# Expert gates spread by transfers instead of matmuls, and the PSUM banks dealt out anew

## What was changed

The matmul with `pair_rows` and ACT's copy of it go. The gates of a sample are turned once as a 128 x 128 block, copied by ACT, stored to DRAM, and read back by transfers that repeat each expert's row over 64 partitions: 16 transfers a sample in the first expert stage, 8 in the second, each of 64 x 1024 float32. In the first expert stage the freed bank and one of the two `o_bank` banks go to the second branch, which now has four banks (`h2_bank`) with four `silu` buffers, while the first branch has two; `o_bank` has one bank, so a pair's output matmuls wait for the weighing of the pair before. The preparation of the next sample begins at slot 0, from a copy of the rows of its own (`x_ln`), and the search for the top two is cut into four pieces at four slots (in the second expert stage all at slot 19). There `o_bank` keeps two banks, and the freed bank separates the `x` side from the `y` side. The order of slots on PE, ACT and DVE otherwise stays.

```diff
...
-        at_sum, at_centre, at_square, at_variance, at_norm = 10, 10, 12, 14, 14
-        at_turn, at_high, at_router, at_top, at_tanh, at_gates = 18, (19, 21), 22, 23, 25, 26
-        at_half, at_residual = 24, 25
+        at_sum, at_centre, at_square, at_variance, at_norm = 0, 1, 3, 5, 6
+        at_turn, at_high, at_router, at_top, at_tanh, at_gates = 10, (11, 13), 15, (16, 17, 18, 19), 21, 22
+        at_half, at_residual, at_last, at_last_residual, at_columns = 23, 24, 6, 7, 26
...
-        gate_t = [sb(f"gate_t{q}", [64, 1024], F16) for q in range(2)]
+        gate_t = [sb(f"gate_t{q}", [8 * experts, 128]) for q in range(2)]
+        gate_bc = [sb(f"gate_bc{q}", [128, pairs, 1024]) for q in range(2)]
...
-        h_bank, o_bank = psum("h_bank", [128, 4, 512]), psum("o_bank", [128, 2, 512])
-        bc_bank, misc = psum("bc_bank", [128, 512]), psum("misc", [128, 512])
+        if gelu:
+            h_bank, o_bank = psum("h_bank", [128, 4, 512]), psum("o_bank", [128, 2, 512])
+            x_bank, y_bank = psum("x_bank", [128, 512]), psum("y_bank", [128, 512])
+        else:
+            h_bank, h2_bank = psum("h_bank", [128, 2, 512]), psum("h2_bank", [128, 4, 512])
+            o_bank, x_bank = psum("o_bank", [128, 1, 512]), psum("x_bank", [128, 512])
+            y_bank = x_bank
...
+            def store_gates(n, q):
+                sp.wait_ge(gate_ready, n + 1)
+                sp.dma_start(gate_rows[q].rearrange("e (g t) -> (e g) t", g=8), gate_t[q][:, :]).then_inc(gates_out[q], 16)
+
+            def spread_gates(n, q, half):
+
+                sp.wait_ge(gates_out[q], half * 16 + 16)
+                at_least(sp, weighted_ready, n * 2 * pairs - 2 * pairs)
+                for k in range(pairs):
+                    for e in range(2):
+                        src = gate_rows[q][2 * k + e:2 * k + e + 1, :].to_broadcast([64, 1024])
+                        sp.dma_start(gate_bc[q][64 * e:64 * e + 64, k, :], src).then_inc(gates_in[k], 16)
...
-            def gate_high(n, q, r):
-                act.wait_ge(gates_turned, n * 2 + r + 1)
-                at_least(act, bc_mm, n * pps - pps)
-                nc.scalar.activation(gate_t[q][0:32, r * 512:r * 512 + 512], misc[0:32, :], ACT.Copy
-                                     ).then_inc(gate_hi_t, 1)
+            def gate_columns(n, q, half):
+                act.wait_ge(gates_turned, n + 1)
+                at_least(act, gates_out[q], half * 16)
+                nc.scalar.activation(gate_t[q][:, :], y_bank[0:8 * experts, 0:128], ACT.Copy).then_inc(gate_ready, 1)
...
-            def spread_gates(i, kk):
-                act.wait_ge(bc_mm, i * pps + kk + 1)
-                at_least(act, weighted_ready, i * pps + kk - 3)
-                nc.scalar.activation(gate_bc[:, kk % 4, :], bc_bank[:, :], ACT.Copy).then_inc(bc_ready, 1)
...
-                    at_least(act, hidden_ready, i * ups + u - 1)
-                    nc.scalar.activation(silu[:, u % 2, :], h_bank[:, u % 2, :], ACT.Silu).then_inc(silu_ready, 1)
+                    at_least(act, hidden_ready, i * ups + u - 3)
+                    nc.scalar.activation(silu[:, u % 4, :], h_bank[:, u % 2, :], ACT.Silu).then_inc(silu_ready, 1)
...
-            def gate_low(n, q, r):
-                dve.wait_ge(gate_hi_t, n * 2 + r + 1)
-                span = slice(r * 512, r * 512 + 512)
-                nc.vector.tensor_tensor(gate_t[q][32:64, span], misc[0:32, :], gate_t[q][0:32, span], ALU.subtract
-                                        ).then_inc(gate_ready, 1)
...
-                nc.vector.tensor_tensor(hidden[:, u % ring, :], silu[:, u % 2, :], h_bank[:, 2 + u % 2, :], ALU.mult
+                at_least(dve, o_ready, i * 2 * pairs + (u - ring) // upp + 1)
+                nc.vector.tensor_tensor(hidden[:, u % ring, :], silu[:, u % 4, :], h2_bank[:, u % 4, :], ALU.mult
...
-                    ins = nc.vector.tensor_tensor(dst, o_bank[:, kk % 2, :], gate_bc[:, kk % 4, :], ALU.mult)
+                    ins = nc.vector.tensor_tensor(dst, o_bank[:, 0, :], gate_bc[q][:, k, c * 512:c * 512 + 512], ALU.mult)
...
-            def turn_gates(n, r, i):
+            def turn_gates(n, i):
                 pe.wait_ge(gates_ready, n + 1)
-                if r:
-                    pe.wait_ge(gate_ready, n * 2 + 1)
-                elif gelu:
-                    at_least(pe, y_t_ready, i * 2 + 1)
-                else:
-                    at_least(pe, y_ready, i * 2 + 1)
-                for g in range(4):
-                    last = nc.tensor.transpose(misc[0:32, g * 128:g * 128 + 128], gates[:, r * 4 + g, :],
-                                               identity[:, :])
-                last.then_inc(gates_turned, 1)
-
-            def spread_gates(i, q, kk):
-                c, k = kk // pairs, kk % pairs
-                pe.wait_ge(gate_ready, i * 2 + c + 1)
-                at_least(pe, bc_ready, i * pps + kk)
-                nc.tensor.matmul(bc_bank[:, :], pair_rows[:, k, :], gate_t[q][:, c * 512:c * 512 + 512],
-                                 start=True, stop=True).then_inc(bc_mm, 1)
+                at_least(pe, y_bank_read, i * 2 + 1)
+                nc.tensor.transpose(y_bank[:, 0:128], gates[:, :, :].rearrange("p e g -> p (e g)"), identity[:, :]
+                                    ).then_inc(gates_turned, 1)
...
-                at_least(pe, hidden_ready, i * ups + u - (3 if gelu else 1))
                 for m in range(n_in):
-                    dst = h_bank[:, u % 4 if gelu else 2 * m + u % 2, :]
+                    if gelu:
+                        at_least(pe, hidden_ready, i * ups + u - 3)
+                        dst = h_bank[:, u % 4, :]
+                    elif m == 0:
+                        at_least(pe, silu_ready, i * ups + u - 1)
+                        dst = h_bank[:, u % 2, :]
+                    else:
+                        at_least(pe, hidden_ready, i * ups + u - 3)
+                        dst = h2_bank[:, u % 4, :]
...
-            def outputs(i, kk):
-
-                pe.wait_ge(hidden_ready, i * ups + (kk + 1) * upp)
-                at_least(pe, weighted_ready, i * pps + kk - 1)
+            def outputs(i, g):
+
+                pe.wait_ge(hidden_ready, i * ups + (g + 1) * upp)
+                at_least(pe, weighted_ready, i * 2 * pairs + g - gelu)
                 for n in range(upp):
-                    u = kk * upp + n
+                    u = g * upp + n
                     e = n % 2
-                    last = nc.tensor.matmul(o_bank[64 * e:64 * e + 64, kk % 2, :], w_out[:, column(u), :],
+                    last = nc.tensor.matmul(o_bank[64 * e:64 * e + 64, g % 2 if gelu else 0, :], w_out[:, column(u), :],
                                             hidden[:, u % ring, :], start=n < 2, stop=n >= upp - 2)
                 last.then_inc(o_ready, 1)
...
```

More of the change, by code:

```diff
@@ L54, in every_other, with moe_stage @@
     return columns.rearrange("p (j e t) -> p j e t", e=2, t=128)[:, :, r, :]
-def moe_stage(nc, name, gelu, x_rows, more_rows, y_dest, weights, samples, semaphores):
+def moe_stage(nc, name, gelu, x_rows, more_rows, y_dest, gate_rows, weights, samples, semaphores):
     experts = 8 if gelu else 16
@@ L69, in moe_stage @@
     pairs = units // upp
-    ups, pps = 2 * units, 2 * pairs
+    ups = 2 * units
+    adds = pairs - 1
     ring = 8
@@ L125, in moe_stage @@
             x_next = sb("x_next", [128, 512])
+        else:
+            x_ln = [sb(f"x_ln{q}", [128, 512]) for q in range(2)]
         x = [sb(f"x{q}", [128, 512]) for q in range(2)]
         xs = [sb(f"xs{q}", [128, 1024], F16) for q in range(2)]
[L129 removed]
+        gate_t = [sb(f"gate_t{q}", [8 * experts, 128]) for q in range(2)]
+        gate_bc = [sb(f"gate_bc{q}", [128, pairs, 1024]) for q in range(2)]
         y = [sb(f"y{q}", [128, 512]) for q in range(2)]
@@ L137, in moe_stage @@
         top1, top2, place, margin, tanh_half, share1, share2 = (sb(f"top{n}", [128, 8]) for n in range(7))
-        gates = sb("gates", [128, 8, 32])
-        silu = sb("silu", [128, 2, 512])
+        gates = sb("gates", [128, 16, 8])
+        silu = sb("silu", [128, 4, 512])
         hidden = sb("hidden", [128, ring, 512])
-        gate_bc = sb("gate_bc", [128, 4, 512])
         weighted = sb("weighted", [128, 2, 512])
         total = sb("total", [128, 2, 512])
-        h_bank, o_bank = psum("h_bank", [128, 4, 512]), psum("o_bank", [128, 2, 512])
-        bc_bank, misc = psum("bc_bank", [128, 512]), psum("misc", [128, 512])
+        if gelu:
[5 more added lines that the diff above has]
+            y_bank = x_bank
         loaded, filled = sem("loaded"), sem("filled")
@@ L151, in moe_stage @@
         x_in = [sem(f"x_in{q}") for q in range(2)]
+        x_ln_in = None if gelu else [sem(f"x_ln_in{q}") for q in range(2)]
         y_out = [sem(f"y_out{q}") for q in range(2)]
@@ L207, in sample @@
                     load_x(i + 2, q)
+                if not gelu and left > 1:
+                    load_x_ln(i + 2, q)
```

(139 more changed lines are left out.)

119 lines of the change are left out of this document (60 added, 59 removed).

## What the kernel has to compute

```
# (a) first layer, x: normalised tokens [32, 1024, 64]
logits = x @ gate_w + gate_b                     # 16 experts
top2 of softmax(logits), renormalised to sum 1   # dispatch [tokens, 16]
h1 = einsum('bsd,edh->bseh', x, w1); h2 = einsum('bsd,edh->bseh', x, w2)
hidden = silu(h1) * h2
out = einsum('bseo,bse->bso', einsum('bseh,eho->bseo', hidden, w3), dispatch)
t = t + out
# (b) second layer: 8 experts, layer norm gain and shift per expert
h = gelu(xe @ W1 + b1); y = h @ W2 + b2
out = sum over the two chosen experts of weight * y
```

## Where the time went without the edit

| | |
|---|---|
| median of 3 runs | 4258.0 us (4256.61 to 4259.25) |
| profiled execution: time, span | 4259.98 us, 4258.2 us |
| PE busy | 3969.9 us (93%) |
| DVE busy | 2553.1 us (60%) |
| ACT busy | 2288.7 us (54%) |
| POOL busy | 1706.8 us (40%) |
| mean granted TensorE clock | 0.983 of full |
| DMA | 143.63 MB, mean 34 GB/s |

### One profiled run, no edit

The page is one execution under the profiler, slowest core; times in us unless marked ns, Lnnn a source line. Parts: engine busy times, 40 slices in busy tenths (PEclk is TensorE's granted clock), DMA queues, the critical chain, the costliest instruction groups (busy, mean ns, idle before and its releaser), DMA issues. The chain is left out here.

```text
span 4258.2 us, 90705 instructions
## 1 busy us (share of the span) xinstructions
PE 3969.9 (93%) x28896; PEld 1526.1 (36%) x28896; DVE 2553.1 (60%) x4721; ACT 2288.7 (54%) x4045; POOL 1706.8 (40%) x1762
## 2 busy tenths in 40 slices
PE   6999969999999999999999779999699999999999
PEld 3555533333333333333333234444333333333333
DVE  3555547777777777777777546666444444444443
ACT  3444435555555555555555423222277777777776
POOL 3454424343433334333443323333144444444443
PEclk9999989999999999999999889999799999999999
DMA  1111110000000000000000067777300000000000
GB/s 56 45 47 47 44 54 6 11 11 11 11 11 11 11 6 11 11 11 11 11 10 11 30 100 117 118 119 116 76 16 23 22 22 22 22 22 21 17 21 11
DMA packets 171183, 143.63 MB, mean 34 GB/s; under 512 B 117456, under 2 KB 118416, under 8 KB 170320
## 3 DMA queue, kind: packets, MB, share of 16 engines
q1 hardware_dynamic: 166352, 132.93, 14.9%
q10 hardware_dynamic: 4608, 8.39, 0.7%
HBM read 98.57 MB, written 42.68 MB: 33 GB/s over the span
## 5 line engine op out<-in xcount | busy, mean ns | idle before, releaser
L287 POOL TENSOR_TENSOR F_total<-F_total,F_weighted 128x512 f32<-128x512 f32 x640 | 813.0, 1270 | 1665.1 <-DVE F_weighted L505 1105.4
L630 PE MATMUL F_h_bank<-F_xs,F_w_hi 128*128 128x512 f16 x3072 | 1176.9, 383 | 36.3 <-DVE F_hidden L485 35.8
L631 PE MATMUL F_h_bank<-F_xs,F_w_lo 128*128 128x512 f16 x3072 | 1165.7, 379 | 0.0
L641 PE MATMUL F_o_bank<-F_hidden,F_w_out 128*64 128x512 f32 x4096 | 1048.2, 611 | 1.9 <-ACT F_hidden L350 0.9
L485 DVE TENSOR_TENSOR F_hidden<-F_silu,F_h_bank 128x512 f32<-128x512 f32 x1024 | 697.8, 684 | 442.0 <-ACT F_silu L354 426.2
L350 ACT ACTIVATE F_hidden<-F_h_bank,F_b 128x512 f32<-128x512 f32 x1024 | 674.5, 688 | 274.3 <-PE F_h_bank L631 264.9
L354 ACT ACTIVATE F_silu<-F_h_bank 128x512 f32<-128x512 f32 x1024 | 609.9, 597 | 285.7 <-PE F_h_bank L631 285.2
L342 ACT ACTIVATE F_gate_bc<-F_bc_bank 128x512 f32<-128x512 f32 x768 | 457.4, 596 | 468.4 <-PE F_bc_bank L619 446.8
L630 PEld LDWEIGHTS F_h_bank<-F_xs,F_w_hi 128*128 128x128 f16 x3072 | 298.3, 97 | 601.2 <-issue 182.6
L1456 DVE TENSOR_TENSOR C_products<-C_y_bank,C_t 128x512 f32<-128x512 f32 x512 | 318.1, 684 | 226.6 <-PE C_y_bank L1518 226.6
L641 PEld LDWEIGHTS F_o_bank<-F_hidden,F_w_out 128*64 128x64 f32 x4096 | 225.4, 135 | 476.3 <-issue 356.8
(11 more groups left out here) (161 smaller groups left out, 4270.1 us busy)
## 6 DMA issues: line engine op xcount, KB each, us to landing
C_windows<-padded SPq DMA_DIRECT2D x256, 152.0 KB, 5.7
A_x_cm<-in_x SPq DMA_DIRECT2D x64, 128.0 KB, 2.7
A_x_half<-in_x SPq DMA_DIRECT2D x64, 128.0 KB, 2.7
rows<-A_out SPq DMA_DIRECT2D x32, 256.0 KB, 2.0
F_x<-rows SPq DMA_DIRECT2D x32, 256.0 KB, 2.8
rows<-F_y SPq DMA_DIRECT2D x32, 256.0 KB, 2.8
C_x<-rows ACTq DMA_DIRECT2D x32, 256.0 KB, 3.9
padded<-C_part SPq DMA_DIRECT2D x256, 32.0 KB, 2.1
```

Of the source, the lines that this page charges most:

```text
L287: nc.gpsimd.tensor_tensor(total[:, c, :], total[:, c, :], weighted[:, k % 2, :], ALU.add).then_inc(added, 1)
L630: nc.tensor.matmul(dst, w_hi[m][:, w:w + 128], cols, start=True, stop=False)
L631: nc.tensor.matmul(dst, w_lo[m][:, w:w + 128], cols, start=False, stop=True).then_inc(h2_ready if m else h1_ready, 1)
L641: last = nc.tensor.matmul(o_bank[64 * e:64 * e + 64, kk % 2, :], w_out[:, column(u), :], hidden[:, u % ring, :], start=n < 2, stop=n >= up ...
```

## On the chip

New time over old: 1.051, so slower.

The changed kernel takes 4474.09 us (median of 4 runs, 4472.75 to 4476.73) against 4257.31 us before in the same session: a ratio of 1.051, 95% interval 1.0491 to 1.0528, 217 us slower. The forecast was 4290.

The account below looks back on a forecast made before the run. PE was taken to bound both expert stages before, a ring around the single output bank the first stage after. 4258 - 118 (second stage) + 144 (first) + 8 (prologues) = 4292, called 4290 us, 4215 to 4345 in 8 of 10 cases.

Parts of the forecast that it names:

- the gain in the second stage: Second expert stage: removing the gate matmul and second gate transpose frees 3.7 us a sample on PE, 118 us over 32.
- the size of what lengthens the ring: First expert stage: PE work behind the outputs and DVE top-two and gate steps overrunning slack add 2.5 us a sample.
- the transfers taken as hidden: Gates' way through DRAM has ten slots before first use and stays hidden, save perhaps 8 us in the two prologues.
- nearly all of it comes off: Second stage: PE is all but always busy, so nearly all the 118 us of removed PE work shortens the time.
- The ring around the single bank: First stage: outputs, first-branch matmuls, silu, hidden product and weighing wait in a circle, 3.64 us a pair, 58.2 a sample.
- The rival: Extra steps fit the ring's slack, handovers overlap: first stage 58 us a sample, kernel about 4200 us; chance of faster 0.22.
- The 8 us put on the two prologues: The two prologues: the only place where the gates' way through DRAM might show, perhaps 8 us in all.

## Review

### Why the direction was right and the size wrong

The main cause of the slowdown is the single output bank of the first expert stage, together with the order on DVE, which weighs a pair only after the next slot's hidden product. With two output banks in the changed kernel, and two instead of four for the second branch, 4474.09 us became 4122.6; with the single bank kept and DVE weighing first it became 4154.22; with one bank put into the kernel before, 4256 became 4641. The second cause is the gate transfers, which stopped DVE at the turn of the loop: issued later, they gave 70 us back. Three steps of the prediction failed: the gain in the second stage, the size of what lengthens the ring, and the transfers taken as hidden.

**The gate matmul in the second stage: right in what it frees, wrong in what is gained.** The prediction took 3.7 us a sample off PE, 118 us in all, because PE was all but always busy. By a window of 400 us in each trace PE was busy 398.57 before, at 36.45 us a sample, and 379.37 after, at 34.30: 36.32 and 32.53 us a sample, so 3.79 us of work did go. But PE's idle time rose from 0.13 to 1.77 us a sample, and the stage gained 69 us (1166.5 to 1097.5). The step that failed is "nearly all of it comes off". PE's waits in that window of the kernel after:

```profile
PE F_y_bank L653 <- ACT F_y_t L373: 10.5, 11, 1.0
PE F_o_bank L682 <- ACT F_hidden L383: 7.1, 18, 0.5
```

The gate transpose waits about 0.95 us a sample for ACT to empty the bank it shares with the results, and output matmuls wait for the last GELU; that PE's shorter slots no longer cover these waits is our reading. Over the whole stage the two came to 29.7 and 19.1 us, about the 49 that were missed, where the kernel before had 0.9 us of waits for the GELU and none for that transpose. No run moved the transpose, so the cause is read from the traces and not shown.

**The ring around the single bank: right.** Outputs, first-branch matmuls, silu, hidden product, weighing were put at 3.64 us a pair, and the trace repeats them every 3.63. The rival, that the extra steps fit in the ring's slack and the stage takes 58 us a sample, didn't come about: it took 64.8. The order inside the ring was shown too: with the single bank kept and DVE weighing ahead of the hidden product the kernel took 4154.22 us, and undisturbed pairs followed each other in 2.84 us.

**What lengthens the ring: undersized.** The prediction added 2.5 us a sample for PE and DVE steps that fall into it. This term was too small. With the gate transfers issued later, which takes out the stops of DVE told of next, the first stage took 1994.3 us, 62.3 a sample, so what lengthens the ring cost 4.2 over its 58.1, some 54 us more in 32 samples than forecast. The dearest turn is the one with the last two pieces of the top-two search, 5.49 us for 3.63. A scalar_tensor_tensor on 128 x 128 took 1.34 us there, beginning beside a POOL add of 1.26 us and ending just after it; the same instruction took 0.29 us on average in the kernel before, where it stood at another slot. The Trainium skill, page "SBUF — State Buffer", section "Who interferes with whom", says that a DVE instruction with two SBUF inputs contends with a GpSimd instruction that reads SBUF. This trace agrees, with 1.34 us beside POOL's 1.26, though no run moved one of the two. PE also ran at the lower clock after long waits: after 2.58 us of idle that ended at 1512.33 us, the granted clock was 0.50 of full (1.2 GHz of 2.4) from 1513.8 to 1516.0 us, and the matmuls there took 0.63 us instead of 0.38. In a window of 400 us of this stage it was 0.96 on average, against 1.00 before. How the 4.2 us divide between late steps and clock was not measured.

**The transfers of the gates: wrong, they were not hidden.** The prediction compared only when gates are made and when they are first used, and put 8 us on them. They did come in time: DVE's waits of the first stage name no transfer. But their 4 MB a sample fill all DMA engines for some 18 us (4 MB at 234 GB/s) from slot 27 on, over the turn of the loop, and DVE then stood still twelve times for 7.5 us, 90 us in all; in the stretch of one such stop, 1532 to 1541 us, one packet of instructions moved. At the sample boundary inside the loop's body the same transfers brought no stop. With the transfers issued after the turn these stops were gone and the kernel took 4404.44 us, 70 us less. That the stop is the load of DVE's instructions is an inference, not shown: it rests on "issue" as the only thing waited for, the one instruction packet, the place in the loop and the run with the transfers issued later. The inference agrees with the Trainium skill, page "Runtime: NRT & Kernel Launch", section "Instruction fetch mechanics": a taken branch whose target is not in the engine's instruction buffer makes it fetch the target by DMA before it goes on. In the kernel before, where the DMA engines were all but idle in this stage, ACT had 12 waits of the same name, 1.8 us at most:

```profile
ACT F_gate_bc L342 <- issue: 21.1, 12, 1.8
```

**The sum.** Forecast and measured for the first stage: +144 and +286 us; for the second: -118 and -69. The 142 us missed in the first are about 80 for the stops (what moving the transfers took off that stage) and 54 for what lengthens the ring; most of the other 8 is that a sample before took 55.9 us over the whole stage and not the 56.2 of the stretch that the prediction read; the 49 in the second are about PE's new waits. The 8 us put on the two prologues did not show: outside the two stages the span changed by less than 1 us. Without ring and stops (two output banks and later transfers) the same change takes 4061.65 us, 196 under before.

### What to carry to other kernels

Before a double-buffered accumulator is given one bank, write out the ring it closes: not only its producer and its reader, but all that stands ahead of the reader in its engine's order and what that waits for. If the ring is longer than the bound engine's own period, every step placed on it later costs its full time; put the reader first in its engine's order, or keep the second bank. Work moved from the bound engine to the DMA engines was not free here at the moments when another engine turned a loop, so check what the DMA engines carry at the turn, and look for "issue" in the waits.

### What the runs showed that was not expected

- A loop's turn cost DVE 7.5 us while the gate transfers kept the DMA engines full, twelve times in the first stage; with the transfers issued some 10 us later none was seen. In the kernel with two banks the stops cost about the same (84.2 us).
- The slow spell behind a stop: PE's first-branch matmuls behind 6.48 us of idle took 0.61 and 0.63 us instead of 0.38, with a granted clock of 0.50 of full from 1541.5 to 1544.5 us and 1.00 again from 1545, so a stop of 7.5 us delayed the outputs by 5.8 us at once and by 1.6 us more over the next pair (outputs at 1531.96, 1541.35 and 1546.56 us, against 3.63 a pair).
- Cheap work freed, little gained: ACT lost 452 us of busy time, DVE 77 and PE 242, in a kernel that became 217 us longer.
